# Two or four heads' narrow causal tiles in one PSUM buffer, for the exponential and for the maximum

### Which function is being tuned?

```python
# layer 0: b = 8, n = 1024, d = 256, H = 16, HS = 16
q, k, v = jnp.split(qkv, 3, axis=-1)
scores = jnp.einsum('bhki,bhqi->bhkq', k, q) / math.sqrt(HS)
mask = jnp.arange(n)[:, None] <= jnp.arange(n)[None, :]
scores = jnp.where(mask, scores, jnp.float32(NEG_INF))
prob = jax.nn.softmax(scores, axis=2)
combined = jnp.einsum('bhkq,bhkl->bhql', prob, v)
...
# layer 1: the same sizes, all keys count for all queries
sc = jnp.einsum('bhqd,bhkd->bhqk', q * gh, k) / jnp.sqrt(jnp.asarray(dh, x.dtype))
at = jax.nn.softmax(sc, axis=-1)
out = jnp.einsum('bhqk,bhkd->bhqd', at, vv)
```

### Which lines change?

Where a diagonal tile is 128 columns wide, the four heads' tiles are written side by side into one PSUM bank; where it is 256 columns wide, two heads' tiles are. One exponential, or one maximum over the last axis, then covers the bank, and in the first pass one causal matmul adds the mask for all heads in it, with the causal tile repeated. The tiles of 384 and 512 columns stay as they are. In the first pass of a unit the shared tiles come first, then the others head by head. The model that makes the order sees the new widths, and so the whole order is made anew.

```diff
--- before.py
+++ after.py
@@ -83,6 +83,19 @@
     return HALF if layer(n) == 1 else min(HALF, (t + 1) * P - half * HALF)
 
 
+def together(width):
+
+    return {P: QH, 2 * P: 2}.get(width, 1)
+
+
+def heads_of(j, width):
+    return range(j + 1 - together(width), j + 1)
+
+
+def ends(width):
+    return range(together(width) - 1, QH, together(width))
+
+
 def max_diagonal(n, t, half):
     return layer(n) == 0 and half == t // 4
 
@@ -161,9 +174,9 @@
     behind = (n - 1, 1, key_tiles(n - 1, 1) - 1) if n else None
     for hq in range(2):
         for kt in range(key_tiles(n, hq)):
-            for j in range(QH):
+            for j in ends(HALF - first_col(n, hq, kt)):
                 out.append(("score", (n, hq, kt, j)))
-                if j == 1:
+                if j == 1 or together(HALF - first_col(n, hq, kt)) == QH:
                     if heads:
                         out.append(("heads", heads))
                         heads = None
@@ -177,8 +190,10 @@
 
 def first_stages(n):
     out = [("max_init", (n,))] if layer(n) == 0 else []
-    return out + [("max", (n, j, t, half)) for j in range(QH) for t in range(TT) for half in range(2)
-                  if max_width(n, t, half) > 0]
+    tiles = [(max_width(n, t, half), t, half) for t in range(TT) for half in range(2) if max_width(n, t, half) > 0]
+    out += [("max", (n, j, t, half)) for many in (QH, 2) for width, t, half in tiles if together(width) == many
+            for j in ends(width)]
+    return out + [("max", (n, j, t, half)) for j in range(QH) for width, t, half in tiles if together(width) == 1]
 
 
 
@@ -204,10 +219,12 @@
 
 def width_of(kind, args):
     if kind == "score":
-        return (HALF - first_col(*args[:3])) / HALF
+        width = HALF - first_col(*args[:3])
+        return together(width) * width / HALF
     if kind == "product":
         return (HALF - first_col(*args)) / HALF
-    return max_width(args[0], args[2], args[3]) / HALF
+    width = max_width(args[0], args[2], args[3])
+    return together(width) * width / HALF
 
 
 PE_COST = {"ln_turn": 0.46, "hy_turn": 0.46, "heads": 0.46, "rank": 0.12, "tile_turn": 0.23, "o_turn": 0.46, "up_turn": 0.46,
@@ -454,7 +471,8 @@
             cost = PE_COST.get(kind)
             if cost is None:
                 cost = {"score": 0.225, "max": 0.225, "product": 0.95}[kind] * width_of(kind, args)
-                cost += 0.06 if kind == "max" and max_diagonal(args[0], args[2], args[3]) else 0.0
+                cost += (0.06 * together(max_width(args[0], args[2], args[3]))
+                         if kind == "max" and max_diagonal(args[0], args[2], args[3]) else 0.0)
             self.clock["pe"] = t = max(self.clock["pe"], t) + cost
             if i == 0 and kind != "product":
                 b = min(range(N_BANK), key=lambda x: self.free(self.user[x]))
@@ -893,9 +911,11 @@
                 pe.wait_ge(s[f"max_in{slot}"], 48 * (n // SLOTS + 1))
                 if n == 0:
                     pe.wait_ge(s["act_ones"], SLOTS)
-            pe.matmul(bank[:, c0:HALF], c.kstack[slot][0:SROWS + MROWS, j, kt * P:(kt + 1) * P],
-                      c.qstack[slot][0:SROWS + MROWS, j, hq * HALF + c0:(hq + 1) * HALF],
-                      start=True, stop=True).then_inc(s["pe_scores"], 1)
+            for k, head in enumerate(heads_of(j, HALF - c0)):
+                m = pe.matmul(bank[:, k * (HALF - c0):(k + 1) * (HALF - c0)],
+                              c.kstack[slot][0:SROWS + MROWS, head, kt * P:(kt + 1) * P],
+                              c.qstack[slot][0:SROWS + MROWS, head, hq * HALF + c0:(hq + 1) * HALF], start=True, stop=True)
+            m.then_inc(s["pe_scores"], 1)
         elif kind == "product":
             n, hq, kt = args
             bi, quad = divmod(n, NQ)
@@ -912,19 +932,23 @@
                     pe.wait_ge(s[made], o.after(made, "values", bi, 3))
             for j in range(QH):
                 m = pe.matmul(c.pv[32 * j:32 * j + VC, c0:HALF], c.values[bi % 2][:, kt, QH * quad + j, :],
-                              c.prob[o.rank["score", (n, hq, kt, 3)] // QH % 2][:, j, c0:HALF],
+                              c.prob[o.rank[kind, args] % 2][:, j, c0:HALF],
                               start=(kt == 0), stop=(kt == key_tiles(n, hq) - 1))
             m.then_inc(s["pe_product"], 1)
         elif kind == "max":
             n, j, t, half = args
             slot, width = n % SLOTS, max_width(n, t, half)
-            if (j, t, half) == (0, 0, 0):
+            if (t, half) == (0, 0) and j == ends(width)[0]:
                 pe.wait_ge(s[f"stack_in{slot}"], 192 * (n // SLOTS + 1))
             diag = max_diagonal(n, t, half)
-            m = pe.matmul(bank[:, 0:width], c.qstack[slot][0:SROWS, j, t * P:(t + 1) * P],
-                          c.kstack[slot][0:SROWS, j, half * HALF:half * HALF + width], start=True, stop=not diag)
+            many = together(width)
+            for k, head in enumerate(heads_of(j, width)):
+                m = pe.matmul(bank[:, k * width:(k + 1) * width], c.qstack[slot][0:SROWS, head, t * P:(t + 1) * P],
+                              c.kstack[slot][0:SROWS, head, half * HALF:half * HALF + width], start=(k == 0),
+                              stop=(k == many - 1 and not diag))
             if diag:
-                m = pe.matmul(bank[:, width - P:width], c.ident_bf[:], c.causal[:], start=False, stop=True)
+                m = pe.matmul(bank[:, 0:many * width].rearrange("p (m w) -> p m w", m=many)[:, :, width - P:width], c.ident_bf[:],
+                              c.causal[:].rearrange("p (o w) -> p o w", o=1).to_broadcast((P, many, P)), start=False, stop=True)
             m.then_inc(s["pe_max"], 1)
         elif kind in ("ln_turn", "hy_turn"):
             bi, t2 = args
@@ -1094,11 +1118,13 @@
             bank = c.bank[o.bank[kind, args]]
         if kind == "score":
             n, hq, kt, j = args
-            c0, step_ = first_col(n, hq, kt), n_score // QH
+            c0, step_ = first_col(n, hq, kt), o.rank["product", (n, hq, kt)]
+            many = together(HALF - c0)
             act.wait_ge(s["pe_scores"], n_score + 1)
-            if j == 0 and step_ >= 2:
+            if j == many - 1 and step_ >= 2:
                 act.wait_ge(s["pe_product"], step_ - 1)
-            act.activation(c.prob[step_ % 2][:, j, c0:HALF], bank[:, c0:HALF], ACT.Exp,
+            act.activation(c.prob[step_ % 2][:, j + 1 - many:j + 1, c0:HALF],
+                           bank[:, 0:many * (HALF - c0)].rearrange("p (m w) -> p m w", m=many), ACT.Exp,
                            scale=SCALE).then_inc(s["act_exp"], 1)
             n_score += 1
         elif kind == "product":
@@ -1233,7 +1259,9 @@
             n, j, t, half = args
             width = max_width(n, t, half)
             dve.wait_ge(s["pe_max"], n_max + 1)
-            dve.tensor_reduce(c.maxes[n % 2][:, half, j, t:t + 1], bank[:, 0:width], AX, ALU.max,
+            many = together(width)
+            dve.tensor_reduce(c.maxes[n % 2][:, half, j + 1 - many:j + 1, t],
+                              bank[:, 0:many * width].rearrange("p (m w) -> p m w", m=many), AX, ALU.max,
                               negate=True).then_inc(s["dve_max"], 1)
             n_max += 1
         elif kind == "max_init":
@@ -1640,7 +1668,7 @@
             if j < QH - 1 or not diagonal(n, hq, kt):
                 continue
             c0 = first_col(n, hq, kt)
-            view = c.prob[o.rank[kind, args] // QH % 2][:, :, c0:c0 + P]
+            view = c.prob[o.rank["product", (n, hq, kt)] % 2][:, :, c0:c0 + P]
             pool.wait_ge(s["act_exp"], o.after("act_exp", "score", *args))
             pool.affine_select(out=view, in_=view, compare_op=ALU.is_ge, fill=0.0, base=0, pattern=[[0, QH], [1, P]],
                                channel_multiplier=-1).then_inc(s["pool_mask"], 1)
```

### What does the profiler show before the change?

One profiled execution on the slowest core, in us unless ns is written; L12 is line 12 of the kernel. 1 busy time (PEld: TensorE's weight loads), 2 busy tenths in 40 slices (PEclk: granted clock), 3 DMA queues, 4 the chain that ended last, 5 costly groups with the idle time before them and its releaser, 6 DMA issues.

```text
span 4190.5 us, 60136 instructions
## 1 busy us (share of the span) xinstructions
PE 3928.0 (94%) x21728; PEld 1881.6 (45%) x21728; DVE 2891.0 (69%) x6182; ACT 2368.9 (57%) x4441; POOL 762.4 (18%) x832
## 2 busy tenths in 40 slices
PE   6898999899999899998999989999899999999997
PEld 3444544345444454344544445434454444544442
DVE  5776487575776767766777658776587665776773
ACT  2564466454566546565565655656456564566665
POOL 2312211222110221102211022111321112111100
PEclk7998999999999999999999999999999999999999
DMA  6444231342332432333332432324232442211210
GB/s 177 81 76 92 54 63 33 73 90 56 60 46 65 84 47 38 52 72 78 43 51 44 79 70 36 51 58 81 57 43 41 78 85 50 34 34 21 34 19 11
DMA packets 159191, 247.00 MB, mean 59 GB/s; under 512 B 32176, under 2 KB 83632, under 8 KB 157616
## 3 DMA queue, kind: packets, MB, share of 16 engines
q1 hardware_dynamic: 152272, 225.60, 29.4%
q0 software_dynamic: 6144, 16.79, 1.4%
q10 hardware_dynamic: 480, 0.79, 0.1%
HBM read 96.01 MB, written 44.83 MB: 34 GB/s over the span
## 4 chain that ended last, share of the span: by engine, by line
PE 76%; issue 5%; ACT 5%; DMA 5%; DVE 4%; SPq 3%; POOL 2%; POOLq 0%; DVEq 0%; ACTq 0%
PE pv L914 17%; PE bank L896 15%; PE bank L924 13%; PE bank L1045 5%; PE bank L1035 5%; PE bank L982 4%; PE bank L1027 3%; PE bank L1011 2%; PE bank L1019 2%; PE bank L971 2%; ACT prob L1101 2%; DVE maxes L1236 2%; PE bank L944 1%; SPq L822 1%; PE bank L990 1%
## 5 line engine op out<-in xcount | busy, mean ns | idle before, releaser
L1101 ACT ACTIVATE prob<-bank 128x512 f32<-128x512 f32 (+3 forms) x3584 | 1851.6, 552 | 1334.3 <-PE bank L896 1319.9
L1236 DVE TENSOR_REDUCE maxes<-bank 128x1 f32<-128x512 f32 (+3 forms) x3584 | 2030.6, 624 | 503.4 <-PE bank L924 360.3
L896 PE MATMUL bank<-qstack,kstack 99*128 99x512 bf16 (+3 forms) x3584 | 1181.5, 364 | 70.4 <-DMA qstack<-mpart 35.2
L924 PE MATMUL bank<-kstack,qstack 96*128 96x512 bf16 (+3 forms) x3584 | 1046.7, 363 | 41.7 <-DVE maxes L1236 21.8
L914 PE MATMUL pv<-prob,values 128*17 128x512 f32 (+3 forms) x7168 | 880.8, 564 | 39.5 <-POOL prob L1645 19.0
L896 PEld LDWEIGHTS bank<-qstack,kstack 99*128 99x128 bf16 x3584 | 322.7, 98 | 909.3 <-ACT prob L1101 334.6
L924 PEld LDWEIGHTS bank<-kstack,qstack 96*128 96x128 bf16 x3584 | 346.0, 99 | 421.6 <-DVE maxes L1236 82.4
L1645 POOL TENSOR_SCALAR_AFFINE_SELECT prob<-prob 128x512 f32<-128x512 f32 x256 | 168.8, 660 | 811.0 <-ACT prob L1101 810.8
L914 PEld LDWEIGHTS pv<-prob,values 128*17 128x17 f32 x7168 | 119.3, 95 | 358.7 <-issue 180.6
L1045 PE MATMUL bank<-wcon,hid 128*128 128x256 f32 x1024 | 264.5, 386 | 4.5 <-ACT hid L1172 3.4
L1035 PE MATMUL bank<-normT,wexp 128*128 128x256 f32 x1024 | 264.9, 382 | 1.7 <-ACT prob L1101 1.5
(11 more groups left out here) (181 smaller groups left out, 3192.0 us busy)
## 6 DMA issues: line engine op xcount, KB each, us to landing
qstack<-part SPq DMA_DIRECT2D x384, 128.0 KB, 6.2
kstack<-part SPq DMA_DIRECT2D x378, 128.0 KB, 6.5
w_tile<-in_expert_w SPq DMA_DIRECT2D x120, 384.0 KB, 3.1
x_tile<-sorted_x SPq DMA_DIRECT2D x120, 128.0 KB, 3.2
sorted_y<-y_tile SPq DMA_DIRECT2D x120, 128.0 KB, 1.7
acc<-in_x SPq DMA_DIRECT2D x8, 1024.0 KB, 5.4
x_scratch<-acc SPq DMA_DIRECT2D x32, 256.0 KB, 2.1
acc<-x_scratch SPq DMA_DIRECT2D x8, 1024.0 KB, 4.8
```

Source lines behind the costliest of these rows:

```text
L896: pe.matmul(bank[:, c0:HALF], c.kstack[slot][0:SROWS + MROWS, j, kt * P:(kt + 1) * P], c.qstack[slot][0:SROWS + MROWS, j, hq * HALF + c0:( ...
L924: m = pe.matmul(bank[:, 0:width], c.qstack[slot][0:SROWS, j, t * P:(t + 1) * P], c.kstack[slot][0:SROWS, j, half * HALF:half * HALF + widt ...
L1101: act.activation(c.prob[step_ % 2][:, j, c0:HALF], bank[:, c0:HALF], ACT.Exp, scale=SCALE).then_inc(s["act_exp"], 1)
L1236: dve.tensor_reduce(c.maxes[n % 2][:, half, j, t:t + 1], bank[:, 0:width], AX, ALU.max, negate=True).then_inc(s["dve_max"], 1)
```

### How fast was the old version?

| | before |
|---|---|
| time, median of 3 runs | 4186.89 us (4177.78 to 4190.6) |
| profiled execution: time / span | 4192.43 us / 4190.5 us |
| granted TensorE clock, mean | 0.968 |
| TensorE matmul busy | 3928.0 us, 94% |
| VectorE busy | 2891.0 us, 69% |
| ScalarE busy | 2368.9 us, 57% |
| GpSimd busy | 762.4 us, 18% |
| chain that ended last: TensorE | 76% of the span |
| exponentials / maxima | 3584 / 3584 |

### Did it help?

The edit saved 1.2% of the run time.

| | before | after |
|---|---|---|
| time, median | 4187.81 us (4177.78 to 4190.6) | 4137.20 us (4135.23 to 4140.15) |
| profiled execution: span | 4190.5 us | 4138.4 us |
| granted TensorE clock, mean | 0.968 | 0.973 |
| TensorE matmul busy | 3928.0 us | 3896.9 us |
| VectorE / ScalarE busy | 2891.0 / 2368.9 us | 2868.3 / 2321.2 us |

Each side is four runs. The ratio of the times is 0.9884, with a 95% interval of 0.9869 to 0.9900: 51 us less.

The account below looks back on a forecast made before the run. The prediction took TensorE to bound the kernel, with 76% of the chain, and counted nothing for its matmuls. Only 27 us of removed waits was subtracted: 4187 - 27 gives 4160 us, range 4118 to 4200 us.

Parts of the forecast that it names:

- The ScalarE and VectorE savings: Layer-0 units: 320 fewer exponentials save 46 us of ScalarE, 320 fewer maxima 37 us of VectorE, counting only where TensorE waited.
- The step that failed: Narrow layer-0 steps: one exponential for four ends 0.43 us sooner; six tenths of 44 us of TensorE waits go, 27 us.
- The rows under the 44 us: TensorE's waits in one layer-0 block of about 205 us: maxima 2.1, exponentials 1.9, mask 1.5 us; times eight blocks.
- The way to the other side: Remade order, wide tiles filled first: 1 us new waits in 32 units, about 4205 us; slower by over 0.3%: chance 0.15.

### Why was the prediction right in its number and wrong in its cause?

**The main cause is the order of stages, made anew for the shared tiles.** With the same sharing of banks and instructions in both passes, but every engine and the DMA queue in the old order, the kernel took 4186.75 us against 4190.48 of before (ratio 0.9990, 0.9981 to 1.0000). With the new order it took 4137.20 us (0.9884). So at most about 4 of the 51 us are there without the new order. Inside the new order, one exponential and one maximum for each head again, and all else kept, gave 4151.13 us (0.9904): the merged instructions are worth 8 to 14 us there, and 38 us stay without them. Those 38 us are the new order and the shared banks together; the new order with every head in its own bank wasn't run.

**What the new order does with it.** TensorE's columns are the same (3551.5 and 3549.6 us at nominal pace). Its idle fell by 32 us in gaps of up to 3 us, all of it in the first six of the 16 blocks, and by 19 us in 15 longer waits instead of 22. From block 6 on, the steady part, the gain is in the long waits alone: they fell from 62.3 to 23.3 us. The largest share is a wait for the maximum's rows in each of four layer-1 blocks, 26.7 us in all, of which nothing is left; waits for expert tiles fell from 12.8 to 3.3 us. With the sharing in the old order both stayed (24.7 and 9.5 us). The first six blocks pay some of it back: their long waits grew from 64.6 to 85.0 us. Work moved too: in blocks 8 and 9 the pair went from 505.7 to 498.7 us while the layer-0 block lost 10 us and the layer-1 block gained 3, because 40 feed-forward matmuls (32 of the second product, 8 of the first; 8.6 us at their nominal step of 215 ns) moved from one to the other. Which displacement closed which wait wasn't tried.

**The ScalarE and VectorE savings.** I had put them at 46 and 37 us of busy time: the page shows 47.7 and 22.7. VectorE's was mis-sized. The lengths of its maxima fell by 43 us (3584 x 624 ns to 3264 x 672 ns), but their busy time by 29 us (2030.6 to 2001.6), because reductions that stand in a queue overlap; the other 6 us lie in other instructions of VectorE and weren't traced. That these savings count only where TensorE waits was right: with the sharing in the old order the kernel was at most 4 us faster.

**The step that failed** is the one that took the gain for latency of the narrow steps. I had taken 5.5 us of waits from one stretch of the trace, times eight layer-0 blocks, 44 us, and said that fewer round trips through the two score banks would remove six tenths of them, 27 us. The round trips did go: TensorE's idle after the 128-column scores fell from 26.4 to 1.4 us, and to 0.8 us in the old order. But in the old order all its idle together fell from 617.3 to 610.2 us only. Most of what closed at one place was met at others; 16 us of it stand in the wait for the mask, which grew from 19.0 to 35.2 us. The rows under the 44 us were weak as well: more than half of that stretch, 735 to 940 us, lies in a layer-1 block (the border is at 849 us), a layer-0 block took 235 us and more and not 205, and the waits weren't sorted by tile width, so they weren't the narrow tiles' own. The forecast of 4160 us was 23 us short of the measured 4137.2 us. That it lies within the range is luck: the 27 us were put down to a mechanism that by itself gave 4 us at most, and the 51 us came from another.

**The way to the other side**, new waits from a new order, was real and larger than I had priced it, and it worked through the DMA queue, not through wide tiles that fill late. I had put it at 1 us in each of 32 units and the time at 4205 us, which these terms don't give: 4187 + 32 is 4219 us, and with the gain taken off, 4160 + 32, it is 4192 us. With only the second pass shared, in an order made for it, the kernel took 4231.1 us: five times the three loads of the maximum's rows stood behind the 12 loads of a later unit's stack on SyncE, and TensorE waited 22 us each time. With the five pairs swapped it took 4172.1 us. With the first pass merely resequenced and nothing shared it took 4219.3 us, with five waits of about 17 us behind a block load that was issued late. The new order of the change itself has one wait of the first kind, of 21.7 us, in block 4; it is most of the 26 us by which that block grew (264.6 to 290.4 us).

**What stays open.** Whether the new order is good because the sharing leaves it room, or by luck, isn't settled. For luck speaks that new orders ended anywhere from 51 us faster to 42 us slower than before; that the loss of one slow order (4231 us) was shown, and that of the other (4219 us) read from its trace, to come from where loads stood in the DMA queue; and that the steady gain of the good one is, again, in waits for loads. For room speaks that the three orders made with the first pass shared all came out fast (4137, 4143 and 4153 us), and the two made without it both slow. An order made anew for a kernel that shares nothing, with the DMA queue mended, wasn't run, and neither was the old order with the three loads issued earlier.

### What carries over to other kernels?

Where a static order is computed from costs, a change of an instruction is two changes: compare it once in the old order before its gain or loss is put down to the instruction. In a kernel bound by one in-order engine, a stall closed at one place says little until the sum of all its idle has been taken; here 26 us closed after the narrow scores and all idle time fell by 7 us. Look at the queue that issues the DMAs first when a new order is slow: three small loads behind a dozen others, five times, cost this kernel 59 us, more than the whole change gained.

### What did the runs show of the hardware that I had not expected?

- Short instructions overlap when they stand ready in a queue. With one exponential for each head again, four of 128 columns in a row and one signal, one took 305 ns from start to end, but 256 of them kept ScalarE busy for 51.0 us, 199 ns each; for VectorE it is 280 ns and 54.4 / 256 = 212 ns. Apart, before, they kept it busy for 68.3 / 256 = 267 ns and 71.8 / 256 = 280 ns. So 320 more exponentials cost 19 us of busy time, not the 46 that I had worked out from the lengths of single ones.
- Issuing a load of a stack's rows takes 0.64 us of SyncE from one to the next (12 from 1218.62 to 1226.28 us in the kernel after), so 12 of them are a delay of 7.7 us for whatever stands behind. Loads behind them also land later: 8.7 us from their first issue to the matmul that waited, against 3.6 us when they were issued ahead.
- A matmul over a bank with the causal tile repeated by a zero stride went at the pace of its columns: a nominal step of 220 ns at 512 columns beside 58 ns at 128.
